# A fused GRU, LoRA mixture and expert layer on one core: expert transfers begun step by step, in parts

### What is the reference?

```python
def cell(h, x):                      # 512 steps in a row, batch 4, width 512
    i_r, i_z, i_n = split(x @ W_ih + b_ih)
    h_r, h_z, h_n = split(h @ W_hh + b_hh)
    r, z = sigmoid(i_r + h_r), sigmoid(i_z + h_z)
    n = tanh(i_n + r * h_n)
    return (1 - z) * n + z * h
hs = scan(cell, cond, x)
x = x + hs @ weight.T + lora_mixture(hs)         # top 2 of 8, rank 16
s = linear_sample(x, grid=cond)                  # along the sequence
logits = s @ gate_w.T + gate_b                   # top 2 of 8 experts
for e in range(8):
    h = s @ w1[e].T + b1[e]                      # 512 -> 1024
    y = h[:, 0::2] * sigmoid(1.702 * h[:, 0::2]) * (h[:, 1::2] + 1)
    x = x + (y @ w2[e].T + b2[e]) * routing_weight(e)
```

### What does the change do?

The six parts of a tile's weights (0.5 MB each, four for the up and two for the down projection) are begun at one step of the recurrence each, SyncE waiting for the state from which that step starts. The transfers of the head (block of x, output of the block before, gate inputs in three parts, weights of the first two tiles) are put on steps of their own too. In the preparation every load and store of a half is cut in two, the second begun one step behind the first. In the last block, where no recurrence runs, the weights come in the same six parts, without waits for steps. The bytes are those of before, and no matmul or other arithmetic is changed.

```diff
-MOE_LOAD = {s + (3 if n < 13 else 2): n + 2 for s, n in MOE_STORE.items() if n + 2 < 2 * E}
+MOE_LOAD = {s + (2 if n in (6, 10, 11, 12, 13) else 3): n + 2 for s, n in MOE_STORE.items() if n + 2 < 2 * E}
...
-            def load_half(n):
-                sp.dma_start(wm32[0][:, n % 2 * HALF:(n % 2 + 1) * HALF], w_moe[n]).then_inc(stage_in[n % 2], 16)
+            def load_half(n, part):
+                lo, hi = part * HALF // 2, (part + 1) * HALF // 2
+                sp.dma_start(wm32[0][:, n % 2 * HALF + lo:n % 2 * HALF + hi], w_moe[n, :, lo:hi]
+                             ).then_inc(stage_in[n % 2], 16)
+
+            def store_half(n, part):
+                sp.wait_ge(S["moe_lo"], (n + 1) * PER)
+                sp.dma_start(scratch[n, :, part], wm[:, 1, n % 2, part]).then_inc(stored[n % 2], 16)
...
-            load_half(0)
-            load_half(1)
+            for n in range(2):
+                for part in range(2):
+                    load_half(n, part)
...
-                if s in MOE_STORE:
-                    n = MOE_STORE[s]
-                    sp.wait_ge(S["moe_lo"], (n + 1) * PER)
-                    sp.dma_start(scratch[n], wm[:, 1, n % 2]).then_inc(stored[n % 2], 16)
-                if s in MOE_LOAD:
-                    load_half(MOE_LOAD[s])
+                for part in range(2):
+                    if s - part in MOE_STORE:
+                        store_half(MOE_STORE[s - part], part)
+                    if s - part in MOE_LOAD:
+                        load_half(MOE_LOAD[s - part], part)
+            store_half(2 * E - 1, 1)
...
-            def load_up(f, j):
-                at = j % ring(f)
-                if f or j > 1:
+            def piece_of(e, n):
+
+                at = n * WIDTH
+                return experts[e, :, at // HALF, :, at % HALF:at % HALF + WIDTH]
+
+            def place_of(f, j, n):
+
+                at = n * WIDTH
+                return weights(f, j)[:, at // HALF, :, at % HALF:at % HALF + WIDTH]
+
+            def load_up(f, j, n):
+                if n == 0 and (f or j > 1):
                     sp.wait_ge(S["up_mm"], 2 * (f * NT + max(j + 1 - ring(f), 0)))
                 e = expert_of(f, j)
-                w = weights(f, j)
-                sp.dma_start(w[:, 0], experts[e, :, 0]).then_inc(up_in[at], 16)
-                sp.dma_start(w[:, 1, :, 0:UPW - HALF], experts[e, :, 1, :, 0:UPW - HALF]).then_inc(up_in[at], 16)
-                sp.dma_start(ring_b[at][0:2], up_bias[e]).then_inc(up_in[at], 16)
-
-            def load_down(f, j):
-                at = j % ring(f)
-                if f or j > 1:
+                sp.dma_start(place_of(f, j, n), piece_of(e, n)).then_inc(up_in[j % ring(f)], 16)
+                if n == K - 1:
+                    sp.dma_start(ring_b[j % ring(f)][0:2], up_bias[e]).then_inc(up_in[j % ring(f)], 16)
+
+            def load_down(f, j, n):
+                if n == 0 and (f or j > 1):
                     sp.wait_ge(S["down_mm"], f * NT + max(j + 1 - ring(f), 0))
                 e = expert_of(f, j)
-                sp.dma_start(weights(f, j)[:, 1, :, UPW - HALF:], experts[e, :, 1, :, UPW - HALF:]
-                             ).then_inc(down_in[at], 16)
+                sp.dma_start(place_of(f, j, K + n), piece_of(e, K + n)).then_inc(down_in[j % ring(f)], 16)
 
...
-            def gi_load(q, half):
-
-                sp.dma_start(gi[:, half].rearrange("p m b t -> p (m b t)"), gates_in[q]).then_inc(gi_in[half], 16)
-
-            def load_block(f):
-                if f:
+            def gi_load(q, half, part):
+
+                m = slice(part * G3 // 3, (part + 1) * G3 // 3)
+                sp.dma_start(gi[:, half, m], gates_in[q].rearrange("p (m b t) -> p m b t", b=B, t=TB)[:, m]
+                             ).then_inc(gi_in[half], 16)
+
+            def load_block(f, q):
...
+            def load_head(f, s):
+
+                g = f + 1
+                if s < 2:
+                    load_block(f, s)
+                if 2 <= s < 4 and f:
+                    store_out(f - 1, s - 2)
+                if 4 <= s < 16:
+                    j, n = (s - 4) // 6, (s - 4) % 6
+                    if n < K:
+                        load_up(f, j, n)
+                    else:
+                        load_down(f, j, n - K)
+                if 16 <= s < 19:
+                    gi_load(2 * g + 1, 1, s - 16)
+                if s == 19:
+                    sp.wait_ge(S["scattered"], (f + 1) * B * 2 * 16)
+                    load_rows(f, 0)
+                    load_rows(f, 1)
+
+            def load_slot(f, j, u):
+
+                g = f + 1
+                if u == 0 and 1 <= j < NT - 1:
+                    load_up(f, j + 1, K - 1)
+                if u == 0 and j in (7, 9, 11) and g + 1 < FB:
+                    gi_load(2 * g + 2, 0, (j - 7) // 2)
+                if u in (1, 2) and j >= 2:
+                    load_down(f, j, u - 1)
+                if u == 1 and j >= 2:
+                    store_y(f, j - 2)
+                if u == 2 and j + 2 < NT:
+                    load_rows(f, j + 2)
+                if u >= 3 and j + 2 < NT:
+                    load_up(f, j + 2, u - 3)
+
+
             for f in range(FB - 1):
-                g = f + 1
-                sp.wait_ge(S["h_ready"], g * FT + 1)
-                gi_load(2 * g + 1, 1)
-                load_block(f)
-                if f:
-                    store_out(f - 1)
-                for j in range(2):
-                    sp.wait_ge(S["h_ready"], g * FT + 5 + 5 * j)
-                    load_up(f, j)
-                    load_down(f, j)
-                sp.wait_ge(S["scattered"], (f + 1) * B * 2 * 16)
-                load_rows(f, 0)
-                load_rows(f, 1)
+                for s in range(20):
+                    sp.wait_ge(S["h_ready"], (f + 1) * FT + s + 1)
+                    load_head(f, s)
                 for j in range(NT):
-                    if j + 2 < NT:
-                        load_up(f, j + 2)
-                        load_rows(f, j + 2)
-                    if j and j + 1 < NT:
-                        load_down(f, j + 1)
-                    if j:
-                        store_y(f, j - 1)
-                    if j == 6 and g + 1 < FB:
-                        sp.wait_ge(S["h_ready"], g * FT + TB + 1)
-                        gi_load(2 * g + 2, 0)
+                    for u in range(SLOT):
+                        sp.wait_ge(S["h_ready"], (f + 1) * FT + HEAD + j * SLOT + u + 1)
+                        load_slot(f, j, u)
+                store_y(f, NT - 2)
                 store_y(f, NT - 1)
 
             f = FB - 1
             sp.wait_ge(S["h_ready"], FB * FT + 1)
-            load_block(f)
-            store_out(f - 1)
+            for q in range(2):
+                load_block(f, q)
+            for q in range(2):
+                store_out(f - 1, q)
             for j in range(LAST_RING):
-                load_up(f, j)
-                load_down(f, j)
+                for n in range(K):
+                    load_up(f, j, n)
+                for n in range(2):
+                    load_down(f, j, n)
...
-                    pe.wait_ge(up_in[j % ring(f)], 48 * loads(f, j))
+                    pe.wait_ge(up_in[j % ring(f)], 16 * (K + 1) * loads(f, j))
...
-                    pe.wait_ge(down_in[j % ring(f)], 16 * loads(f, j))
+                    pe.wait_ge(down_in[j % ring(f)], 32 * loads(f, j))
```

More of the change, by code:

```diff
@@ L25 @@
 UPW = K * 2 * D
+WIDTH = 1024
 PER = 5
@@ L126 @@
 ROW_STORE = {B2_AT + 3: 0, B1_AT + 5: 1}
-PUT = {s for table in (MOE_STORE, MOE_LOAD, X_LOAD, L0_LOAD, GRID_LOAD, GI_STORE, ZERO, ROW_STORE) for s in table}
+MOE_PUT = {s + part for table in (MOE_STORE, MOE_LOAD) for s in table for part in range(2)}
+PUT = MOE_PUT | {s for table in (X_LOAD, L0_LOAD, GRID_LOAD, GI_STORE, ZERO, ROW_STORE) for s in table}
 def pieces(n, parts, slots):
@@ L468, in _ @@
                         sp.dma_start(up_rows[a], b1_rows[:, a]).then_inc(S["row_stored"], 16)
-                if s in MOE_STORE:
-                    n = MOE_STORE[s]
-                    sp.wait_ge(S["moe_lo"], (n + 1) * PER)
-                    sp.dma_start(scratch[n], wm[:, 1, n % 2]).then_inc(stored[n % 2], 16)
-                if s in MOE_LOAD:
-                    load_half(MOE_LOAD[s])
+                for part in range(2):
[4 more added lines that the diff above has]
+            store_half(2 * E - 1, 1)
             for q in range(2):
-                sp.wait_ge(stored[q], 16 * E)
+                sp.wait_ge(stored[q], 32 * E)
                 sp.wait_ge(gi_stored[q], 16 * 5)
@@ L519, in store_y @@
                 sp.dma_start(y_rows[j * P:(j + 1) * P], yo[j % 2]).then_inc(y_stored[j % 2], 16)
-            def gi_load(q, half):
-                sp.dma_start(gi[:, half].rearrange("p m b t -> p (m b t)"), gates_in[q]).then_inc(gi_in[half], 16)
-            def load_block(f):
-                if f:
+            def gi_load(q, half, part):
[3 more added lines that the diff above has]
```

(28 more changed lines are left out.)

### Where does the old version spend its time?

How to read it: one execution, slowest core, us unless ns; L and a number is a source line. 1 busy time by engine, 2 the same in 40 slices (tenths; PEclk the granted TensorE clock), 3 DMA queues, 4 the chain that set the end, 5 groups by cost and what they waited for, 6 DMA issues and landing times.

```text
span 1899.6 us, 94495 instructions
## 1 busy us (share of the span) xinstructions
PE 1728.6 (91%) x40920; PEld 1153.3 (61%) x40920; DVE 1302.3 (69%) x5832; ACT 777.1 (41%) x2709; POOL 299.8 (16%) x601
## 2 busy tenths in 40 slices
PE   5888888878889999998999999988999999988998
PEld 4666676666556566656666566655666566654444
DVE  6788887877767676777766667777777666764323
ACT  5555566643334343332333343432334334323343
POOL 2222222221211111121211001121211001121001
PEclk9999999999999999999999999999999999999999
DMA  6445334345225465426134565426136445339993
GB/s 246 148 165 197 134 147 187 154 176 191 97 88 214 173 227 200 158 76 220 64 129 162 192 232 183 161 66 206 59 138 224 162 176 215 111 96 371 404 372 112
DMA packets 112945, 333.97 MB, mean 176 GB/s; under 512 B 41848, under 2 KB 42000, under 8 KB 100112
## 3 DMA queue, kind: packets, MB, share of 16 engines
q1 hardware_dynamic: 107408, 311.15, 45.0%
q0 software_dynamic: 5120, 16.78, 2.7%
HBM read 263.09 MB, written 64.78 MB: 173 GB/s over the span
## 4 chain that ended last, share of the span: by engine, by line
PE 70%; DVE 16%; ACT 6%; issue 5%; DMA 2%; DVEq 0%; SPq 0%; POOL 0%; ACTq 0%
PE bank L840 17%; PE bank_g L611 15%; PE bank_g L617 12%; PE bank L860 8%; PE bank_g L629 7%; DVE xt L1281 5%; DVE na L1287 3%; DVE pre L1283 3%; ACT rz L978 3%; DVE hs_early L1293 3%; ACT seq_h L978 3%; PE bank L654 2%; PE bank L836 2%; PE bank_l L846 2%; PE bank L822 2%
## 5 line engine op out<-in xcount | busy, mean ns | idle before, releaser
L1664 POOL COPY hxs<-hs 128x32 f16<-128x32 f16 x512 | 225.7, 441 | 1385.8 <-DVE hs L1301 1385.6
L978 ACT ACTIVATE rz<-pre 128x32 f32<-128x32 f32 x512 | 125.7, 245 | 750.9 <-DVE pre L1283 750.1
L611 PE MATMUL bank_g<-whh,hs_early 128*32 128x256 f16 x8192 | 319.0, 275 | 113.2 <-DVE hs_early L1293 110.3
L1281 DVE STREAM_TRANSPOSE xt<-bank_g 128x256 f32<-128x256 f32 x512 | 230.6, 450 | 226.6 <-PE bank_g L617 216.3
L611 PEld LDWEIGHTS bank_g<-whh,hs_early 128*32 128x32 f16 x8192 | 172.0, 96 | 298.7 <-DVE hs_early L1293 287.4
L629 PE MATMUL bank_g<-whh,hs 128*32 128x128 f16 x16384 | 323.3, 219 | 14.6 <-issue 14.4
L617 PE MATMUL bank_g<-whh,hs 128*32 128x256 f16 x8192 | 315.0, 273 | 4.3 <-issue 4.1
L840 PE MATMUL bank<-wm,wih 128*128 128x512 f16 x1272 | 308.6, 381 | 5.2 <-issue 3.0
L629 PEld LDWEIGHTS bank_g<-whh,hs 128*32 128x32 f16 x16384 | 257.4, 97 | 19.4 <-issue 18.5
L617 PEld LDWEIGHTS bank_g<-whh,hs 128*32 128x32 f16 x8192 | 206.4, 96 | 25.8 <-issue 5.7
L978 ACT ACTIVATE seq_h<-na 128x16 f32<-128x16 f32 x512 | 115.1, 225 | 215.9 <-DVE na L1287 215.9
(11 more groups left out here) (237 smaller groups left out, 2062.3 us busy)
## 6 DMA issues: line engine op xcount, KB each, us to landing
wm<-moe_split SPq DMA_DIRECT2D x53, 1536.0 KB
wm<-moe_split SPq DMA_DIRECT2D x53, 1024.0 KB, 6.4
wm<-moe_split SPq DMA_DIRECT2D x53, 512.0 KB
wm<-in_w_moe SPq DMA_DIRECT2D x16, 1536.0 KB, 6.8
moe_split<-wm SPq DMA_DIRECT2D x16, 1536.0 KB, 5.7
wih<-x_rows SPq DMA_DIRECT2D x58, 256.0 KB, 7.8
y_rows<-wih SPq DMA_DIRECT2D x58, 256.0 KB, 4.2
xr<-in_x SPq DMA_DIRECT2D x16, 512.0 KB, 6.7
```

The lines of the kernel that those rows point to most:

```text
L611: mm(bank_g[0][32 * j:32 * j + 32, 0:2 * P], early_cols[:, 8 * B * k:8 * B * (k + 1)], whh[:, 1, k, at:at + 2 * P], start=(k == 0), stop=F ...
L978: return nc.scalar.activation(dst, src, func, **kw)
L1281: link(V.transpose(rows, bank_g[0][:, 0:2 * P].rearrange("p (m c) -> p m c", c=32)))
L1664: Q.tensor_copy(hxs[:, par, :, :, :, col].rearrange("p s k b -> p s (k b)"), hs_new).then_inc(S["h_kept"], 1)
```

### How fast was the old version?

| | |
|---|---|
| time, median | 1904.66 us |
| profiled execution, own time | 1901.47 us |
| its span in the profile | 1899.6 us |
| TensorE matmuls, busy | 1728.6 us (91%) |
| VectorE, busy | 1302.3 us (69%) |
| ScalarE, busy | 777.1 us (41%) |
| DMA queue of SyncE | 311.15 MB, 45.0% of 16 engines' span |

### What happened to the run time?

Run time went down by 1.6%.

The changed kernel takes 1874.81 us against 1906.34 us (medians of the runs measured together); the ratio is 0.9838, with a 95% interval of 0.9819 to 0.9857, so some 30 us less. One of the four runs of either kernel was far slower (4286.78 and 2455.64 us); the ratio leaves it out, and without it the medians are 1904.66 and 1874.37 us. A second measurement of the same kernel, in another set of runs, gave 1872.27 us and 0.9829 (0.9794 to 0.9864), an interval that reaches a little over 2%. The profiled execution of the changed kernel took 1875.25 us, with a span of 1873.3 us; that of the kernel before was quicker than its median (1901.47 us), so the two profiles differ by 26.3 us only.

A forecast was written before the change was run, and what follows sets the result against it. The prediction took TensorE and the round of the recurrence to bound the kernel (chain of waits 70% TensorE, 2% DMA). Its sum was 1904.7 - 16 = 1889 us; it gave 1888 us, range 1872 to 1904.

The forecast's parts named there:

- That weights are not waited for, so beginning them at other times buys nothing by itself: Expert weights in the recurrence: practically never waited for, DMA only 2% of the chain; earlier or later starts bring nothing.
- That instruction packets queue behind the bursts: TensorE beside the recurrence: its instructions, 5.24 MB in 320 packets, queue behind the weight bursts; an inference, no row names it.
- The size of the gain: 16 us: TensorE's "issue" waits: three quarters of 21.3 us expected to go, some 16 us, about 0.8% less time.
- the three largest groups of unexplained waits: TensorE's "issue" waits, 27 times, up to 1.6 us each: 14.4 + 3.9 + 3.0 = 21.3 us.
- three quarters of them: With 0.5 MB begun per step, a packet stands behind a quarter of before; three quarters of 21.3 us go.
- 1 us of stall was taken as 1 us of time: Slots beside the recurrence: nearly all of the some 16 us saved lies on the chain, since TensorE bounds the slots.
- That the slots win it and the last block nothing: Slots beside the recurrence bring the some 16 us; the last block keeps its order and gains nothing.
- The way to the other side: a transfer at every step makes more stalls, 72 us: One more 1.6 us stall in each of 45 tiles adds 72 us, about 1977 us; slower by over 2%: chance 0.04.

### Why was the prediction right?

**The main cause.** Before, a tile's 2 MB of weights and its rows went into the DMA queue at one time, and TensorE's own next instructions, which come by DMA in packets of 256 instructions, began late behind them: 3.41 us after TensorE had entered the block ahead (median, in the 45 slots of six steps beside the recurrence), where packets that made no stall began after 0.96 us. 37 times in an execution TensorE stood still at the start of such a block, 27.80 us in all, and always until 1.2 to 1.6 us after the packet's end. With one part of 0.5 MB begun per step it is 8 times and 3.62 us. The kernel went from 1906.34 to 1874.81 us (ratio 0.9838, 0.9819 to 0.9857), within 2% and within the 1872 to 1904 us that were given, but only 3 us from their faster end: the mechanism was right, the forecast of 1888 us was short of the gain by nearly half.

**That weights are not waited for, so beginning them at other times buys nothing by itself.** Right as far as the runs show: DMA is 2% of the chain of waits before and after, and the gain is all on steps with or right behind a stall. Cutting them buys nothing either: with the weights of before in the same parts, but begun in the old bursts, the kernel took 1902.6 us, ratio 0.9985 (0.9967 to 1.0004).

**That instruction packets queue behind the bursts.** This was an inference; the runs bear it out in three ways. Each of the 37 stalls lies at the start of a block of 256 instructions, behind a late packet. The stalls grow with what is queued at once: in the slots 0.72 us with 0.5 MB, 3.30 us with 1 MB and 14.00 us with 2 MB in an otherwise equal kernel. And a needless copy of 1.5 MB within DRAM per tile, which no engine waits for, raised the changed kernel to 1925.48 us, with 31.52 us of stalls in the slots. A packet does not wait for all that is queued ahead, though. Behind one of the bursts of before, 2.36 MB that had been begun before TensorE entered the block at 589.94 us, the packet ended at 594.33 us with 0.54 MB of the burst still to come. What decides its turn was not tested. The Trainium skill (Runtime: NRT & Kernel Launch, section "Instruction fetch mechanics") says that an engine's instructions come in blocks of 16 KiB (256 instructions), by a DMA queue of its own, while the block before is executed. The trace agrees, with its 320 packets of 16,384 bytes. The same section calls the cost of crossing a block "mostly hidden"; here it was not, by 27.80 us.

**The size of the gain: 16 us, measured some 30.** This is the term that was off, in three places. First, only the three largest groups of unexplained waits were counted, 21.3 us; all stalls were 27.80 us. Second, three quarters of them were expected to go; 87% went (27.80 to 3.62 us). The wait of a packet falls with the bytes queued, but TensorE takes some 5.7 us for a block and can bear 3 us and often over 4 us from entering one to the arrival of the next: waits below that cost nothing at all. So in the slots, where a quarter is queued at once, 0.72 of 19.38 us were left; 2.90 of the 3.62 us lie in the preparation, whose transfers were only halved. Third, 1 us of stall was taken as 1 us of time. The stalled steps and those right behind them were 32.2 us longer for 27.80 us of stalls; why more, no run shows. The two profiles differ by 26.3 us only, since everything else was some 5 us shorter before than in the profile after. The profiled execution of the kernel before was quicker than its median (1901.47 against 1904.66 us without the slowest run), which makes up most of the rest to 30 us.

**That the slots win it and the last block nothing.** Right. The 45 slots went from 879.2 to 856.6 us, and with only the slots scheduled by step the kernel took 1876.85 us (ratio 0.9861, 0.9826 to 0.9897). Behind the last step of the recurrence it is 200.2 us in both. What the prediction did not look at are the three heads, the stretches of 29 steps ahead of the slots, 284.1 to 279.2 us. They owe it not to the new order: with their transfers all put back to the old steps, but the gate inputs loaded in three parts with rows of 4 KB, they took 279.9 us; with one load and rows of 12 KB 285.8 us; with four loads and rows of 12 KB 290.5 us. So it is the form of this load; whether its long rows or something else in it holds the packets stays open, since the bursts of weights made as many stalls in the slots with DMA packets of 2,048 bytes as with those of 12,288 (24 each, 20.02 and 19.38 us). The preparation's cut in two can't be seen in the time (1874.67 us with whole halves).

**The way to the other side: a transfer at every step makes more stalls, 72 us.** It did not come: the slots had 4 stalls with 0.72 us, against 24 with 19.38 us before. Short waits are free as long as the block arrives in time, and with one part per step at most 4 of 162 waits in the slots went over 4 us, against 32 before.

### What carries over to other kernels?

Where an engine stands still for 1 to 3 us, waits for nothing that the profile names and the DMA engines are full, look whether the instruction queue has a packet that ends just before: unrolled code is DMA traffic too, and it waits behind part of what is queued. Spread large prefetches that have time to spare over the steps of the work, with no more queued at once than what delays a packet by less than the time the engine takes for a block; here, in the slots, 0.5 to 1 MB at a time was enough, and 2 MB was not. That is no rule in megabytes: in the kernel with the heads' transfers put back, but in parts, 3 MB of weights were begun at once six times and made no stall, since TensorE took 5.8 us or more for the blocks there and the packets ended at most 4.50 us after it had entered one. Cutting a transfer into parts that are begun together does not help.

### What did the runs show of the hardware?

- TensorE had little more than one block of 256 instructions in hand: it took some 5.7 us in the slots to execute one, and whether it then stood still hung on when the packet with the next one ended. In the slots of all profiles no packet that ended within 3.0 us of TensorE's entering the block made a stall, every one after more than 4.8 us did, and between them it went either way. From the packet's end to the first instruction passed 1.2 to 1.6 us.
- A late packet began late and was not slower: it began 3.41 us after the entry instead of 0.96 us, and took 0.95 us instead of 1.00 us (medians, slots of the kernel before).
- A long stall can cost twice. Behind a standstill of 1.96 us the granted clock was 0.50 (1.2 GHz) for 3.4 us, with 34 matmuls in that time against 91 in the 3.4 us behind it at 2.4 GHz. In the slots of the kernel with the needless copy six of the seven stalls of 1.96 to 3.26 us ran into such a stretch of 3.4 or 6.8 us, one of 1.98 us did not; the kernel before, whose longest stall was 1.63 us, and the changed one had none there.
- In bursts, weights in DMA packets of 2,048 and of 12,288 bytes cost TensorE's instructions the same (20.02 and 19.38 us of stalls in the slots). The gate inputs of the heads, 1.5 MB each time, did not: one stall with 0.36 us with three loads and rows of 4 KB, 3.93 us with one load and 7.45 us with four, both with rows of 12 KB. What makes the difference there is open.
